# Attention residual through TensorE, scaling on ScalarE, final sum on GpSimd, in a retention and mixture-of-experts kernel

## The diff under test

The layernormed input is added on TensorE, before the turning back: a matmul with a diagonal matrix of 0.9 to the power -position starts the sum in `mix_ps`. ScalarE's copy to `mix_t` becomes a relu, and the copy of the input to `mixed` is gone. The scaling of `back_ps` moves from VectorE to ScalarE (`scaled_back`): tile 0 behind the copy of v of tile 0 of A, tile 1 behind the copy of mix tile 2, tile 2 at the head of the next step. The final sum moves from VectorE to the head of GpSimd's step. The layernormed input has four buffers and the loop a body of four images, with eight steps ahead of it in place of six; the constants grow by 384 columns.

```diff
--- before.py
+++ after.py
@@ -22,6 +22,7 @@
 WIDTH = (HALF, HALF, TEXT)
 START = (0, HALF, PATCHES)
 KC = 6
+UNROLL = 4
 HEADS = 8
 HD = P // HEADS
 GAMMA = 0.9
@@ -43,7 +44,7 @@
 CONST_LAYOUT = [
     ("identity", P), ("causal", P), ("block_diag", P), ("before", P), ("ones", P),
     ("select_same", P), ("select_neighbours", 4 * HD), ("cos", TILES * P), ("sin", TILES * P),
-    ("gamma_neg", TILES), ("gamma_pos", TILES), ("head_of_four", 4),
+    ("gamma_neg", TILES), ("gamma_pos", TILES), ("gamma_neg_diag", TILES * P), ("head_of_four", 4),
     ("descending", EXPERTS), ("valid", TILES), ("tile_start", SLOT_TILES),
     ("minus_half", 2),
 ]
@@ -109,10 +110,10 @@
         near_sb = sb("near_sb", [P, 2, GRID, GRID])
         tok_norm = sb("tok_norm", [P, 2, P])
         tok_scaled = sb("tok_scaled", [P, 2, P])
-        token_buf = sb("token_buf", [P, 4 * TILES * P])
-        token_view = token_buf[:, :].rearrange("p (k b t n) -> p k b t n", k=2, b=2, t=TILES)
-        xin = token_view[:, 0, :, :, :]
-        normed = token_view[:, 1, :, :, :]
+        token_buf = sb("token_buf", [P, 6 * TILES * P])
+        token_view = token_buf[:, :].rearrange("p (b t n) -> p b t n", b=6, t=TILES)
+        xin = token_view[:, 0:UNROLL, :, :]
+        normed = token_view[:, UNROLL:, :, :]
         xin_t = sb("xin_t", [P, TILES, P])
         rot_a = sb("rot_a", [P, 2, 2, P])
         rot_b = sb("rot_b", [P, 2, 2, P])
@@ -220,7 +221,7 @@
         names = """const_in par_in w_in qkvw_in txt_in expert_in shared_in
             pad_made pad_written rows_tail grid_init xin_init
             patch_done grid_done tok_done tok_stat tok_meanvar tok_rstd_s tok_normed tok_scaled_s h_done
-            ln1_stat ln1_meanvar xin_done norm_vars ln_rstd_s shift_s k_vars newton_k mixed_init v_init xt_done xt_copied
+            ln1_stat ln1_meanvar xin_done norm_vars ln_rstd_s shift_s k_vars newton_k v_init xt_done xt_copied
             qkv_done rot_done v_done qk_done gn_sum_s gn_mean_s k_cent_s gn_sq_s gn_var_s tok_vareps
             k_norm_s k_scaled_s k_done
             q_turned k_turned q_four_s q_t_s k_t_s state_done state_masked scores_done probs_done mix_done mix_copied back_done mixed_s h2_done
@@ -244,28 +245,31 @@
             eng.sem_inc(s["settled"], 1)
 
         def number(im):
-            return 2 * im[0] + im[1]
+            return UNROLL * im[0] + im[1]
 
         def half_number(im):
-            return im[0] + im[1] // 2
+            return UNROLL // 2 * im[0] + im[1] // 2
 
         def parity(im):
             return im[1] % 2
 
+        def quarter(im):
+            return im[1] % UNROLL
+
         def back(im, d):
             return (im[0], im[1] - d)
 
         def value(im, per, k):
 
-            return 2 * per * im[0] + (per * im[1] + k)
+            return UNROLL * per * im[0] + (per * im[1] + k)
 
         def first(im, d):
 
-            return type(im[0]) is int and 2 * im[0] + im[1] < d
+            return type(im[0]) is int and UNROLL * im[0] + im[1] < d
 
         STAGES = (("P", 0), ("A", 1), ("Q", 2), ("S", 3), ("L", 4), ("G", 5))
         LAST = STAGES[-1][1]
-        PEELED = 6
+        PEELED = 8
 
         def rot_buf(im, t):
 
@@ -283,9 +287,9 @@
                 step(stages)
             for n in range(PEELED):
                 one((0, n), n)
-            with eng.Fori(PEELED // 2, IMAGES // 2) as m:
-                one((m, 0))
-                one((m, 1))
+            with eng.Fori(PEELED // UNROLL, IMAGES // UNROLL) as m:
+                for off in range(UNROLL):
+                    one((m, off))
             for n in range(IMAGES, IMAGES + LAST):
                 one((0, n), n)
 
@@ -334,11 +338,13 @@
             sp.dma_start(w2_sb[:, :], w2).then_inc(s["expert_in"], 16)
             sp.dma_start(sw1_sb[:, :], sw1).then_inc(s["shared_in"], 16)
             sp.dma_start(sw2_sb[:, :, :], sw2).then_inc(s["shared_in"], 16)
-            with sp.Fori(2, IMAGES // 2 - 1) as m:
-                for off in range(2):
+            with sp.Fori(1, IMAGES // UNROLL - 1) as m:
+                for off in range(UNROLL):
                     load_x((m, off))
                     move((m, off - 4))
-            for i in range(IMAGES - 6, IMAGES):
+            for i in range(IMAGES - 8, IMAGES):
+                if i < IMAGES - 6:
+                    load_x((0, i + 4))
                 move((0, i))
 
 
@@ -402,6 +408,13 @@
             def step(st):
                 if "A" in st:
                     ia = st["A"]
+                if "L" in st:
+                    il = st["L"]
+
+                    pool.wait_ge(s["mixed_s"], value(il, TILES, TILES))
+                    settle(pool)
+                    mine = rows[:, bass.ds(number(il) * TILES, TILES), P:2 * P]
+                    nc.gpsimd.tensor_tensor(mine, mixed[:, :, :], mine, ALU.add).then_inc(s["h2_done"], 1)
 
                 def rotated(im, t):
 
@@ -537,8 +550,20 @@
                     if t > 1 or not first(is_, 1):
                         act.wait_ge(s["back_done"], value(is_, TILES, t - 1))
                     nc.scalar.activation(mix_t[:, t % 2, 0:w], mix_ps[:, 0:w],
-                                         ACT.Copy).then_inc(s["mix_copied"], 1)
-
+                                         ACT.Relu).then_inc(s["mix_copied"], 1)
+
+                def scaled_back(im, t):
+
+                    w = WIDTH[t]
+                    act.wait_ge(s["back_done"], value(im, TILES, t + 1))
+                    if t == 0 and not first(im, 1):
+                        act.wait_ge(s["h2_done"], value(im, 1, 0))
+                    elif t == 0:
+                        act.wait_ge(s["xin_init"], 1)
+                    nc.scalar.activation(mixed[0:w, t, :], back_ps[0:w, :], ACT.Identity,
+                                         scale=const("gamma_pos")[0:w, t:t + 1]).then_inc(s["mixed_s"], 1)
+                if il:
+                    scaled_back(il, 2)
                 if is_:
                     act.wait_ge(s["q_turned"], value(is_, 1, 1))
                     if not first(is_, 1):
@@ -561,13 +586,6 @@
                                          ACT.Copy).then_inc(s["k_t_s"], 1)
                     nc.scalar.activation(q_t[:, :, :], q3, ACT.Silu).then_inc(s["q_t_s"], 1)
 
-                    if not first(is_, 1):
-                        act.wait_ge(s["h2_done"], value(is_, 1, 0))
-                    else:
-                        act.wait_ge(s["xin_init"], 1)
-                    act.wait_ge(s["xin_done"], value(is_, 1, 1))
-                    nc.scalar.activation(mixed[:, :, :], xin[:, parity(is_), :, :],
-                                         ACT.Copy).then_inc(s["mixed_init"], 1)
                 if ig:
                     act.wait_ge(s["nt_done"], value(ig, 1, 1))
                     if not first(ig, 1):
@@ -591,11 +609,10 @@
                             scale=rstd[:, k * TILES + t:k * TILES + t + 1])
                     ins.then_inc(s[done_sem], 1)
                 if ia:
-                    if not first(ia, 2):
-
-                        act.wait_ge(s["xt_done"], value(ia, 1, -1))
-                        act.wait_ge(s["mixed_init"], value(ia, 1, -1))
-                    norm_apply(0, ia, lambda t: xin[:, parity(ia), t, :], "xin_done")
+                    if not first(ia, UNROLL):
+
+                        act.wait_ge(s["mix_done"], value(ia, TILES, TILES * (1 - UNROLL)))
+                    norm_apply(0, ia, lambda t: xin[:, quarter(ia), t, :], "xin_done")
                 if iq:
 
                     act.wait_ge(s["k_cent_s"], value(iq, 1, 1))
@@ -638,7 +655,9 @@
                 if ia:
                     v_copy(ia, 0)
                 if is_:
+                    scaled_back(is_, 0)
                     mix_copy(2)
+                    scaled_back(is_, 1)
                 if il:
                     if not first(il, 2):
 
@@ -736,15 +755,18 @@
 
                     if t > 0 or not first(is_, 1):
                         pe.wait_ge(s["mix_copied"], value(is_, TILES, t))
+                    diag = const("gamma_neg_diag")[0:w, t * P:t * P + w]
+                    nc.tensor.matmul(mix_ps[:, 0:w], xin[0:w, quarter(is_), t, :], diag,
+                                     start=True, stop=False)
                     if t > 0:
                         nc.tensor.matmul(mix_ps[:, 0:w], state[:, t - 1, :], q_t[:, t, 0:w],
-                                         start=True, stop=False)
+                                         start=False, stop=False)
                     pe.wait_ge(s["probs_done"], value(is_, TILES, t + 1))
                     for e in range(2):
                         for r in range(4):
                             mm = nc.tensor.matmul(mix_ps[32 * r:32 * r + 32, 0:w],
                                                   v_pad[0:w, bs, t, 2 * r + e, :], probs[0:w, t % 2, 2 * r + e, 0:w],
-                                                  start=(t == 0 and e == 0), stop=(e == 1))
```

(29 more changed lines are left out.)

## The program it belongs to

```python
def _L0_attn_ref(X, Wq, Wk, Wv, gn_weight, gn_bias):
    ...
    q = q * jax.nn.sigmoid(q)
    scores = jnp.einsum('bhsd,bhtd->bhst', q, k)
    msr = scores * decay_matrix(S)[None, None]      # 0.9 ** (n - m) where n >= m
    out = jnp.einsum('bhst,bhtd->bhsd', msr, v)
    out = out.transpose(0, 2, 1, 3).reshape(B, S, Dm)
    out = out + X
    return jax.nn.relu(out)
...
h = _L0_tok_ref(x, ...)
h = jnp.concatenate([h, txt], axis=1)
h = h + _L0_attn_ref(_layernorm(h, axis=-1), ...)
h = h + _L0_ffn_ref(_layernorm(h, axis=-1), ...)
```

## The kernel as it stood

| | |
|---|---|
| median of 3 executions | 568.42 us (567.62 to 569.54) |
| profiled execution, its own time | 567.51 us |
| span in its profile | 565.7 us |
| busy over the span: TensorE, VectorE, ScalarE, GpSimd | 82%, 56%, 43%, 44% |
| busy from 98 to 112 us: the same four | 11.38, 11.47, 7.26, 6.90 of 14.00 us |
| granted TensorE clock from 98 to 112 us | 1.00 of full speed |

### One profiled run, no edit

How to read it: one execution, slowest core, us unless ns; L and a number is a source line. 1 busy time by engine, 2 the same in 40 slices (tenths; PEclk the granted TensorE clock), 3 DMA queues, 4 the chain that set the end, 5 groups by cost and what they waited for, 6 DMA issues and landing times. The chain is left out here.

```text
span 565.7 us, 12958 instructions
## 1 busy us (share of the span) xinstructions
PE 464.8 (82%) x3588; PEld 365.6 (65%) x3589; DVE 318.8 (56%) x1107; ACT 241.2 (43%) x596; POOL 250.8 (44%) x288
## 2 busy tenths in 40 slices
PE   3569778788878798778777689999578999999992
PEld 2446455555555455555344468888468999999992
DVE  2456988888888888888887652111112333444331
ACT  2226466565575565575454332333122333333330
POOL 5256554546554556544541107766602333333332
PEclk9867999999999999999898599999978999999997
DMA  8951612120211211200001106222297777776740
GB/s 310 341 169 43 230 62 65 56 70 26 68 56 56 66 57 37 68 14 12 27 27 40 39 0 222 87 81 66 77 248 241 232 232 235 235 239 235 228 151 0
DMA packets 46921, 67.13 MB, mean 119 GB/s; under 512 B 8602, under 2 KB 35355, under 8 KB 46768
## 3 DMA queue, kind: packets, MB, share of 16 engines
q1 hardware_dynamic: 42768, 57.31, 32.4%
q0 software_dynamic: 3840, 8.06, 4.3%
q10 hardware_dynamic: 288, 1.46, 0.6%
HBM read 46.57 MB, written 14.93 MB: 109 GB/s over the span
## 5 line engine op out<-in xcount | busy, mean ns | idle before, releaser
L506 POOL DMA_INDIRECT out<-token_buf x48 | 47.2, 983 | 101.6 <-DVE token_buf L1333 101.3
L588 ACT ACTIVATE token_buf<-rows,shift,rstd 128x128 f32 (+1 forms) x96 | 40.4, 485 | 64.5 <-DVE shift L1194 64.5
L495 POOL DMA_INDIRECT sorted_rows<-rows,slot_of x48 | 46.6, 970 | 44.6 <-DVE rows L1314 33.9
L773 PE MATMUL bank<-x_sb,patch_w_sb 128*128 128x196 f32 x192 | 48.7, 374 | 8.9 <-DMA x_sb<-in_x 5.9
L1098 DVE TENSOR_TENSOR work<-quad,const_sb 98x784 f32<-98x784 f32 (+1 forms) x48 | 50.8, 1058 | 2.5 <-DVE var_sb L1166 1.0
L969 PE MATMUL bank<-row_t,w_sb 128*128 128x128 f32 x384 | 51.9, 279 | 0.0
L986 PE MATMUL quad<-w_sb,x_sb 128*128 x384 | 51.7, 278 | 0.0
L729 PE MATMUL quad<-work,k_t 64*98 64x392 f32 (+1 forms) x192 | 48.4, 580 | 3.4 <-ACT k_t L560 3.3
L664 ACT ACTIVATE work<-quad 128x324 f32<-128x324 f32 x64 | 28.2, 440 | 52.6 <-PE quad L908 48.5
L678 ACT ACTIVATE row_t<-bank 128x128 f32<-128x128 f32 x48 | 13.3, 277 | 86.1 <-PE bank L957 86.1
L773 PEld LDWEIGHTS bank<-x_sb,patch_w_sb 128*128 128x128 f32 x192 | 35.7, 212 | 21.5 <-issue 12.5
(11 more groups left out here) (124 smaller groups left out, 957.2 us busy)
## 6 DMA issues: line engine op xcount, KB each, us to landing
w_sb<-in_w SPq DMA_DIRECT2D x48, 512.0 KB, 3.6
x_sb<-in_x SPq DMA_DIRECT2D x15, 588.0 KB, 3.7
sorted_rows<-pad_row SPq DMA_DIRECT2D x1, 6240.0 KB, 24.2
rows<-token_buf SPq DMA_DIRECT2D x16, 192.0 KB, 2.4
token_buf<-sorted_rows SPq DMA_DIRECT2D x48, 64.0 KB, 3.1
rows<-sorted_rows SPq DMA_DIRECT2D x1, 2904.0 KB, 13.7
w_sb<-in_w SPq DMA_DIRECT2D x1, 2048.0 KB, 8.7
normed_t_all<-normed_t SPq DMA_DIRECT2D x16, 98.0 KB, 2.1
```

What stands on the lines that cost most here:

```text
L495: nc.gpsimd.indirect_dma_start(out=sorted_rows, out_offset=bass.IndirectOffsetOnAxis(ap=slot_of[0:WIDTH[t], j:j + 1].bitcast(U32), axis=0) ...
L506: nc.gpsimd.indirect_dma_start(out=out_rows, out_offset=bass.IndirectOffsetOnAxis(ap=fin_c[:, off, P:P + 1].bitcast(U32), axis=0), in_=fin ...
L588: ins = nc.scalar.activation(dst(t), rows[:, bass.ds(number(im) * TILES + t, 1), P:2 * P].rearrange("p o c -> p (o c)"), ACT.Identity, bia ...
L773: mm = nc.tensor.matmul(patch_ps, patch_w_sb[:, k, :], x_sb[:, b, k, :], start=(k == 0), stop=(k == KC - 1))
```

## Expected

VectorE was taken to carry the chain in the image loop's 16.7 us steps. The late scaling's 1.9 us delay, less VectorE's savings, left 0.9 us in 13 steps, 11.7 us: predicted 580 us, range 571 to 591.

## Measured

Run time went up by 3.1%.

The changed kernel takes 587.22 us (median of 4 executions, 580.14 to 588.61) against 568.19 us before (567.62 to 569.54): a ratio of 1.0306, 95% interval 1.0221 to 1.0392, slower. The profiled execution took 588.61 us, its span is 586.6 us.

A forecast was written before the change was run, and what follows sets the result against it.

The forecast's parts named there:

- The mechanism: Image loop: tile 0's scaling behind ScalarE's copy of v delays turning back tile 1 and the token matmuls; scaling ends at 163.9.
- first term: Image loop: token statistics start near 165.2, 1.9 us later than before, recurring because they feed the next step's first layernorm.
- The net per step: Image loop: delay less VectorE's savings leaves 0.7 to 1.1 us per step, 0.9 likeliest, in 13 steps: 11.7 us.
- what VectorE is spared: Image loop, set against the delay: scaling within the Newton steps (0.35 us), tile 2's scaling and the sum (0.9 us).
- The terms that were thought small: ScalarE's later work and GpSimd's sum eat some of VectorE's savings, unsized; larger constants may add a few tenths of a us.
- GpSimd's sum: Image loop: the sum now on GpSimd eats some of what VectorE is spared; no size given.
- The larger constants: Enlarged constants of the kernel: may add a few tenths of a us.
- The way to the other side: Image loop: rest of step absorbs the wait, VectorE's 1.6 us come off in 16 images, 25.6 us, 543 us; faster 0.14.

## Looking back

### Why the prediction was right, and where its sum was not

**Main cause.** The change slows the kernel from 568.19 to 587.22 us because ScalarE now scales tile 0 behind its copy of v, and that copy waits for VectorE's rotation. TensorE can't turn tile 1 back before tile 0 is scaled, and the token matmuls stand behind it in TensorE's list. With that scaling alone moved ahead of the copy of v, and all else of the change kept, the kernel took 565.26 us, 22 us less and 0.5% under the kernel before (ratio 0.9946, 0.9918 to 0.9975). In the five steps in which the changed kernel ran at full clock, that took 1.2 us off each (16.38 against 17.56 in the mean). With a delay of the same kind put into the kernel before, and nothing else, by VectorE scaling tile 0 after the rotation, it took 588.09 us.

**The mechanism and its first term held.** The prediction said that the token statistics would start 1.9 us later after the rotation than before. In an undisturbed step VectorE waits 2.08 us for the token matmuls, and from the rotation's end to the statistics it is 2.08 us in place of 0.18, 1.9 us more.

**The net per step held in size, but not against the kernel before.** The prediction took off what VectorE is spared and forecast 0.9 us a step (0.7 to 1.1) in 13 steps, 11.7 us. Against the kernel before with the loop of four alone, in the three steps in which both ran at full clock (8, 14 and 17), the growth is 0.9 us (17.42 against 16.56 in the mean). Against the kernel before itself it is 0.5 us (17.56 against 17.02, five steps), because the longer body made the steps at full clock shorter (16.67 against 17.03 in the mean of seven). The 587.22 us lay inside the range of 571 to 591, above the 580 that were likeliest, and that is in part luck: the sum left out three terms that lengthen the loop and one that shortens it, and the range had room for what was left.

**Missing term: the clock.** The wait leaves TensorE idle for up to 2.9 us in each step, and in several steps it then ran at half its clock: in one, 3.7 us had a mean granted clock of 0.56, VectorE's wait for the tokens grew from 2.08 to 2.84 us, and the step took 18.74 us. The five steps of that kind (granted clock 0.82 to 0.91, the stalled one left aside) took 18.74 us in the mean against 17.16 before, 1.6 us more each, 7.9 us together. From 70 to 250 us the granted clock was 1.00 before, 0.92 after the change, and 0.99 with tile 0 scaled early.

**Missing term: the loop of four.** The prediction spoke of the diff's loop in no term. In the kernel before, with nothing else changed, it costs 5.9 us (574.39 against 568.48 us). The part that is shown is a stall of 3.4 to 3.9 us on VectorE's first instruction of the second pass; in the changed kernel that step took 21.56 us against 17.29. In the traced execution of the kernel with this loop alone the stall was the whole loss at the loop's end; where the rest of the 5.9 us comes from stays open.

**Missing term: the end of the loop.** The last four of the 21 steps took 50.8 us against 43.6 before. They took 50.1 with tile 0 scaled early too, so this isn't the late scaling. Most of it is the last step but one, 15.77 us at a granted clock of 0.50 in both kernels, before 10.08 us at 0.92. With the token matmuls put first that step took 11.53 us, at 0.91. What kept the clock low was not tried.

**The account of the loop.** Its growth of 24.2 us in the traced execution is 2.2 us ahead of the 7th step, 2.7 in the five steps at full clock from there to the 17th, 7.9 in the five at a lowered clock, 4.3 in the stalled one and 7.1 in the last four.

**The terms that were thought small were.** Without the three diagonal matmuls per image the kernel was no faster (592.0 us), so the added TensorE work is off the path. GpSimd's sum takes 1.00 us in place of 0.55, yet the kernel with the early scaling keeps it and is faster than before. The larger constants cost nothing that shows: the fourth `shift` starts at 52.88 us against 53.48 before.

**The way to the other side.** The prediction's rival, all of VectorE's 1.6 us per image coming off, would have given 543 us. With the wait removed, the steps fell by only 0.2 us against the kernel before with the same loop (16.44 against 16.67 in the mean of the seven steps at full clock in both), and by 0.6 against the kernel before itself. One place where the spared time goes is shown: VectorE's rotation waits 10.1 us in 13 waits for TensorE's projection, before 2.7 us in 6. Whether that is all of it was not tried.

**How the loss divides.** With the token matmuls put ahead of the turning back of tile 1, and the scaling left late, the kernel took 574.44 us, 12.8 of the 22 us less. That moved the wait more than it removed it: VectorE no longer waits for the tokens (28.0 us) but for the projection ahead of its rotation (25.9 us in place of 4.2), which stands behind the turning back as the tokens did. In the traced executions some 4 us of the gain also came from a quicker end of the loop. The other 9.2 us go with the wait for the projection and with the clock, which was 0.94; the two were not told apart.

### What to carry to other kernels

When an operation moves to another engine, its price can matter less than its place in that engine's list: ask what the instruction ahead of it waits for, and who stands behind its reader. A single buffer that is turned over (here the one `back_ps`) makes every such delay a wait of the next producer, and of unrelated work that stands behind it in that producer's list. Before giving up such a change, move the one instruction ahead of the wait: here that was the difference between 3% slower and half a per cent faster. To move one reader out of the way is not the same: with the token matmuls put first, the next work behind the wait, the projection, was late in their place.

### What the runs showed of the hardware

With a wait of 2 to 3 us per step on TensorE its clock fell in some steps and not in others. The same transposition took 0.42 us in the step with the low clock and 0.29 in the next, behind waits of 2.69 and 2.87 us, so the length of the last wait alone did not decide it. Nor did the sum of these waits: with 24.8 us of them in 26 pieces the clock was 0.99, with 24.3 us in 26 pieces 0.94. And work alone did not bring it back: at the end of the changed kernel's loop TensorE was busy for 9.30 of 9.30 us and stayed at 0.50.

A loop body of four steps cost more than one of two in place of less. VectorE stood for 3.4 us (3.9 us in the kernel before with this loop, 3.0 us with the early scaling) where the second pass begins, with nothing in the profile that it waited for. The packets of the two instruction queues rose from 25 to 39; the straight code ahead of the loop grew too, from six steps to eight, and the two were not told apart. The longer body also gave something: at full clock its steps took 16.7 us, those of the shorter body 16.9 and 17.3 by turns. The Trainium skill, "Advanced Engine Details and Errata", Control Flow Timing, gives about 108 ns for a compare-and-branch; the measured stall is some thirty times that, so the branch alone doesn't account for it. That it is the loading of instructions fits, and was not shown.
